# First reading of an 8192 x 8192 matrix in half strips of 256 rows by 512 columns instead of strips of 512 rows by 256 columns

## The edit

The first reading goes by half strips: a chunk is 256 rows (8 row groups) by 512 columns, again 2 MB, and four chunks make a half strip over all columns. Sums, root and g are made once per half strip, for half of the strip's rows. A piece (s, u, t) is 256 rows by 512 columns; a product over it is 256 columns wide on TensorE, and it writes one half of the bank. ScalarE sums whole groups of 512 columns, 5 to 8 of the 8 per chunk by how many pieces the chunk keeps, VectorE the rest. sum_quads adds the four partial sums itself by four accumulated products in place of VectorE's addition. LATE falls from 4 to 2 pieces; a buffer moves (y_t) and the step at which a later stage begins moves by 3.

```diff
-    CW = HB * TQ * SQ
+    HG = G // 2
+    HROWS = ROWS // 2
+    CW = B * TQ * SQ
...
-    ACT_GROUPS = 11
-    LATE = 4
+    LATE = 2
...
-    chunks1 = [(s, q, h) for s in range(STRIPS) for q in reversed(range(QS)) for h in range(2)]
+
+    chunks1 = [(s, u, q) for s in range(STRIPS) for u in range(2) for q in reversed(range(QS))]
...
+    act_groups = [{4: 8, 3: 8, 2: 7, 1: 6, 0: 5}[len(pieces_of(n))] for n in range(len(chunks1))]
+    act_upto = [sum(act_groups[:n + 1]) for n in range(len(chunks1))]
+    summed_upto = [sum(g < HG for g in act_groups[:n + 1]) for n in range(len(chunks1))]
...
+    left = {(s, u): [((s, u, t), (0, 1)) for q in reversed(range(QS)) for t in range(TQ * q, TQ * q + TQ) if t < s]
+            for s in range(STRIPS) for u in range(2)}
+    column = {}
+    for s in range(STRIPS):
+        above = [(r, u, s) for r in range(s) if kept(r, s) for u in range(2)]
+        column[s, 0] = [(p, (0,)) for p in above + [(s, 0, s)]]
+        column[s, 1] = [(p, (1,)) for p in above + [(s, 0, s)]] + [((s, 1, s), (0, 1))]
+    halves = [(s, u) for s in range(STRIPS) for u in range(2)]
+    phase1 = [i for k in halves for i in left[k] + column[k]]
...
-    at += 12
+    at += 15
...
-        raw = sb("raw", [P, RAW, G, CW])
+        raw = sb("raw", [P, RAW, HG, CW])
...
+            def sums_root_(s, u):
+                act.wait_ge(sums_full, 2 * s + u + 1)
+                for a in range(A):
+                    ins = nc.scalar.activation(root[SQ * a:SQ * a + SQ, HB * u:HB * u + HB],
+                                               pz[0][SQ * a:SQ * a + SQ, 0:HG].rearrange("p (b a) -> p a b", a=A)[:, a, :],
+                                               ACT.Sqrt)
+                ins.then_inc(sums_root, 1)
+
+            k = 0
+            for n, (s, u, q) in enumerate(chunks1):
                 act.wait_ge(raw_in[n % RAW], CHUNK_IN * (n // RAW + 1))
-                if h == 0 and q == QS - 1 and s >= 2:
-                    act.wait_ge(sums_part, s - 1)
-                for i in range(ACT_GROUPS):
-                    k = ACT_GROUPS * n + i
+                if q == QS - 1 and s >= 2:
+                    act.wait_ge(sums_full, 2 * (s - 2) + u + 1)
+                for i in range(act_groups[n]):
                     if k >= 2:
                         act.wait_ge(raw_by_act, k - 1)
                     nc.scalar.activation(discard[:, k % 2, :], raw[:, n % RAW, i, :], ACT.Copy,
-                                         accum_out=part[:, s % 2, i, 2 * q + h:2 * q + h + 1])\
+                                         accum_out=part[:, s % 2, u, i, q:q + 1])\
                         .then_inc(raw_by_act, 1)
+                    k += 1
+                    if i == 0 and n and q == QS - 1:
+                        sums_root_(*chunks1[n - 1][0:2])
...
+                if act_groups[n] < HG:
+                    nc.vector.tensor_reduce(part[:, s % 2, u, act_groups[n]:HG, q], raw[:, n % RAW, act_groups[n]:HG, :],
+                                            AX.X, ALU.add).then_inc(raw_summed, 1)
+                turn(n, pieces_of(n)[:1])
+                if n and q == QS - 1:
+                    finish_sums(*chunks1[n - 1][0:2])
+                turn(n, pieces_of(n)[1:])
                 if n == 0:
                     norm_x(0)
-                if h == 1 and q == 2 and s + 1 < STRIPS:
+                if u == 1 and q == 2 and s + 1 < STRIPS:
                     norm_x(s + 1)
+            finish_sums(STRIPS - 1, 1)
...
+            def multiply_1(i):
+
+                p, cols = phase1[i]
+                s, u, t = p
+                pe.wait_ge(piece_turned, landed[p] + 1)
+                bank = open_1[s % BANKS1]
+                if i in opens and s == BANKS1 - 1:
+                    pe.wait_ge(const_kept, 1)
+                if i in opens and s >= BANKS1:
+                    pe.wait_ge(prod_saved, saved_1[s - BANKS1])
+                groups = [b for h in cols for b in range(HB * h, HB * h + HB)]
+                for b in groups:
+                    ins = nc.tensor.matmul(bank[:, HROWS * u:HROWS * u + HROWS], g[:, t, b, :], slot(p)[:, b, :],
+                                           start=(b == groups[0] and i in opens),
+                                           stop=(b == groups[-1] and i in closes), skip_group_check=True)
+                ins.then_inc(piece_used, 1)
...
-            def sum_quads(s):
-                pe.wait_ge(sums_part, s + 1)
-                if s >= 1:
-                    pe.wait_ge(sums_root, s)
-                nc.tensor.matmul(pz[0][:, 0:G], quads[:, :, :], part_q[:, :], start=True, stop=True)\
-                    .then_inc(sums_full, 1)
-
-            for s in range(STRIPS):
-                late = max(0, len(left[s]) - LATE)
-                for p in left[s][:late]:
-                    multiply(p)
-                sum_quads(s)
-                for p in left[s][late:]:
-                    multiply(p)
-                pe.wait_ge(g_ready, s + 1)
-                for p in column[s]:
-                    multiply(p)
+            def sum_quads(s, u):
+                n = chunks1.index((s, u, 0))
+                pe.wait_ge(raw_by_act, act_upto[n])
+                if summed_upto[n]:
+                    pe.wait_ge(raw_summed, summed_upto[n])
+                if s or u:
+                    pe.wait_ge(sums_root, 2 * s + u)
+                for q in range(QS):
+                    ins = nc.tensor.matmul(pz[0][:, 0:HG], quads[:, :, :], part[:, s % 2, u, :, q],
+                                           start=(q == 0), stop=(q == QS - 1))
+                ins.then_inc(sums_full, 1)
+
+            i = 0
+            for s, u in halves:
+                for k in range(len(left[s, u])):
+                    if k == max(0, len(left[s, u]) - LATE):
+                        sum_quads(s, u)
+                    multiply_1(i)
+                    i += 1
...
+                if not left[s, u]:
+                    sum_quads(s, u)
+                pe.wait_ge(g_ready, 2 * s + u + 1)
+                for _ in column[s, u]:
+                    multiply_1(i)
+                    i += 1
...
-    first = adj.reshape(16, 4, 32, 4, 4, 4, 4, 32, 2, 2).transpose(0, 4, 8, 6, 2, 3, 1, 9, 5, 7)
+    first = adj.reshape(16, 4, 32, 2, 2, 4, 4, 4, 32, 4).transpose(0, 3, 5, 7, 2, 4, 1, 9, 6, 8)
...
-    laid["adj"] = np.ascontiguousarray(first.reshape(16, 4, 2, 128, 16, 256))
+    laid["adj"] = np.ascontiguousarray(first.reshape(16, 2, 4, 128, 8, 512))
```

More of the change, by code:

```diff
@@ L47, in kept @@
         return t <= s + KEEP[s]
-    chunks1 = [(s, q, h) for s in range(STRIPS) for q in reversed(range(QS)) for h in range(2)]
+    chunks1 = [(s, u, q) for s in range(STRIPS) for u in range(2) for q in reversed(range(QS))]
     order2 = [s for s in reversed(range(STRIPS)) if not kept(s, STRIPS - 1)]
     def pieces_of(n):
-        s, q, h = chunks1[n]
-        return [(s, t, h) for t in range(TQ * q, TQ * q + TQ) if kept(s, t)]
+        s, u, q = chunks1[n]
+        return [(s, u, t) for t in range(TQ * q, TQ * q + TQ) if kept(s, t)]
+    act_groups = [{4: 8, 3: 8, 2: 7, 1: 6, 0: 5}[len(pieces_of(n))] for n in range(len(chunks1))]
+    act_upto = [sum(act_groups[:n + 1]) for n in range(len(chunks1))]
+    summed_upto = [sum(g < HG for g in act_groups[:n + 1]) for n in range(len(chunks1))]
     phase2 = [(s, t, h) for s in order2 for t in range(STRIPS) if not kept(s, t) for h in range(2)]
@@ L65, in gnn_ffn_kernel @@
+    column = {}
[5 more added lines that the diff above has]
+    phase1 = [i for k in halves for i in left[k] + column[k]]
     N1 = len(phase1)
-    place = {p: i for i, p in enumerate(product)}
+    place = {p: i for i, (p, _) in enumerate(phase1)}
@@ L67, in ends @@
+    place.update({p: N1 + i for i, p in enumerate(phase2)})
     def ends(part):
         found = {}
-        for p in part:
-            found[p[0]] = (found.get(p[0], (p,))[0], p)
-        return found
[L74 to L77, removed]
@@ L80, in gnn_ffn_kernel @@
-    before = {s: place[(left[s] + column[s])[max(0, len(left[s]) - LATE)]] for s in range(STRIPS)}
-    slots = [("turned", k, len(product)) for k in range(SLOTS)]
+        for i, s in part:
+            found[s] = (found.get(s, (i,))[0], i)
+        return found
+    ends_1 = ends([(i, p[0]) for i, (p, _) in enumerate(phase1)])
+    ends_2 = ends([(N1 + i, p[0]) for i, p in enumerate(phase2)])
+    opens = {f for part in (ends_1, ends_2) for f, _ in part.values()}
+    closes = {l for part in (ends_1, ends_2) for _, l in part.values()}
@@ L82, in gnn_ffn_kernel @@
+    done_1 = {s: l + 1 for s, (_, l) in ends_1.items()}
+    done_2 = {s: l + 1 for s, (_, l) in ends_2.items()}
+    before, n = {}, 0
+    for s, u in halves:
+        if u == 0:
+            before[s] = n + max(0, len(left[s, u]) - LATE)
+        n += len(left[s, u]) + len(column[s, u])
+    slots = [("turned", k, N1 + len(phase2)) for k in range(SLOTS)]
     slots += [("g", s, before[s]) for s in range(0, STRIPS, 2)]
```

(63 more changed lines are left out.)

## The program it belongs to

```python
def gnn(H, A, W):            # H = layernorm(x): 8192 x 128, A = adj: 8192 x 8192, W: 128 x 128, all f32
    d = jnp.sum(A, axis=1) ** (-0.5)
    return jax.nn.relu((d[:, None] * A * d[None, :]) @ H @ W)

x = x + gnn(layernorm(x), adj, W)
x = x + ffn(layernorm(x))    # per row: argmax of router logits picks 1 of 32 small experts (128 -> 32 -> 128)
```

## Where the time went without the edit

| | |
|---|---|
| time, median of 3 runs | 1255.11 us (1254.28 to 1257.55) |
| profiled execution, its own time / its span | 1255.64 us / 1253.9 us |
| TensorE busy | 1062.9 us (85%) |
| VectorE busy | 826.6 us (66%) |
| ScalarE busy | 677.8 us (54%) |
| TensorE busy in 0:200, 200:300, 300:400, 400:750 us | 95.0, 73.2, 90.0, 350.0 us |
| granted TensorE clock in 50:150, 150:200, 200:300, 300:400, 400:750 us | 0.69, 0.80, 0.86, 0.97, 1.00 of full |
| moved by DMA in 100:150, 200:300, 300:400, 500:600 us | 402, 370, 364, 328 GB/s |
| ScalarE, sum of 128x256, one | 401 ns |
| chunks of adj, first reading | 128 of 2 MB |

### Profiler output for the unedited kernel

The page is one execution under the profiler, slowest core; times in us unless marked ns, Lnnn a source line. Parts: engine busy times, 40 slices in busy tenths (PEclk is TensorE's granted clock), DMA queues, the critical chain, the costliest instruction groups (busy, mean ns, idle before and its releaser), DMA issues.

```text
span 1253.9 us, 12459 instructions
## 1 busy us (share of the span) xinstructions
PE 1062.9 (85%) x3254; PEld 523.6 (42%) x3254; DVE 826.6 (66%) x1234; ACT 677.8 (54%) x3132; POOL 158.3 (13%) x206
## 2 busy tenths in 40 slices
PE   0103644979998999999999999999999989999997
PEld 0001211423433444444444444455555545667545
DVE  3766697697889889898898979053344473333325
ACT  6888888678787679767676756011111102223222
POOL 1000000000000000000000000052100027511474
PEclk9957767989998999999999999999999999999999
DMA  9999999899998999988778876589988849769934
GB/s 379 393 427 392 389 367 406 333 365 382 398 353 353 354 352 356 346 338 326 288 279 309 321 264 251 167 320 328 345 273 273 274 135 343 249 198 288 311 107 150
DMA packets 74088, 391.36 MB, mean 312 GB/s; under 512 B 9288, under 2 KB 29984, under 8 KB 57632
## 3 DMA queue, kind: packets, MB, share of 16 engines
q1 hardware_dynamic: 55680, 358.94, 76.3%
q0 software_dynamic: 9536, 27.32, 6.5%
q10 hardware_dynamic: 8800, 4.30, 1.2%
HBM read 372.70 MB, written 17.83 MB: 311 GB/s over the span
## 4 chain that ended last, share of the span: by engine, by line
PE 67%; DVE 14%; DMA 13%; ACT 4%; issue 1%; DVEq 0%; SPq 0%; ACTq 0%
PE bank L853 55%; DMA raw<-in_adj 13%; DVE turned L652 4%; ACT discard L529 4%; DVE part L677 3%; PE bank L984 2%; PE bank L968 2%; PE bank L953 2%; DVE g L652 2%; PE bank L942 2%; PE bank L883 1%; DVE prod L652 1%; PE bank L897 1%; PE bank L932 1%; DVE xs L637 1%
## 5 line engine op out<-in xcount | busy, mean ns | idle before, releaser
L853 PE MATMUL bank<-turned,g 128*128 128x512 f32 x1644 | 747.3, 603 | 28.1 <-DVE turned L652 27.3
L529 ACT ACTIVATE discard<-raw 128x256 bf16<-128x256 f32 x1408 | 562.8, 401 | 56.5 <-DMA raw<-in_adj 56.1
L853 PEld LDWEIGHTS bank<-turned,g 128*128 128x128 f32 x1644 | 309.2, 193 | 392.2 <-issue 346.3
L652 DVE STREAM_TRANSPOSE turned<-raw 128x1024 f32<-128x1024 f32 x259 | 303.0, 1211 | 4.2 <-PE bank L853 4.2
L529 ACT ACTIVATION_READ_ACCUMULATOR discard<-raw 128x1 f32 x1408 | 263.5, 187 | 0.0
L677 DVE TENSOR_REDUCE part<-raw 128x5 f32<-128x1280 f32 x128 | 186.9, 1465 | 78.4 <-DMA raw<-in_adj 78.3
L426 POOL DMA_DIRECT2D xs<-in_x x32 | 17.7, 552 | 882.5 <-DVE g L659 725.2
L853 PE MATMUL bank<-g 128*128 128x512 f32 x180 | 90.0, 628 | 29.0 <-DVE g L652 24.3
L853 PE MATMUL bank<-prod,g 128*128 128x512 f32 x224 | 106.3, 602 | 3.1 <-DVE prod L652 3.1
L861 PE MATMUL bank<-part_q,quads 128*128 128x16 f32 x32 | 5.7, 255 | 93.2 <-DVE part_q L684 93.2
L546 ACT ACTIVATE root<-bank 32x4 f32<-32x4 f32 x64 | 10.5, 165 | 106.8 <-PE bank L861 106.3
(11 more groups left out here) (125 smaller groups left out, 633.3 us busy)
## 6 DMA issues: line engine op xcount, KB each, us to landing
raw<-in_adj SPq DMA_DIRECT2D x128, 2048.0 KB, 8.7
turned<-in_adj_t SPq DMA_DIRECT2D x152, 512.0 KB, 5.1
xs<-in_x POOLq DMA_DIRECT2D x32, 256.0 KB, 5.8
raw<-in_pack SPq DMA_DIRECT2D x80, 80.5 KB, 3.4
y_rows<-raw POOLq DMA_DIRECT2D x20, 256.0 KB, 7.1
z_rows<-raw POOLq DMA_DIRECT2D x20, 256.0 KB, 4.5
raw<-y_rows ACTq DMA_DIRECT2D x16, 256.0 KB, 4.1
out<-prod SPq DMA_DIRECT2D x12, 256.0 KB, 3.1
```

What stands on the lines that cost most here:

```text
L529: nc.scalar.activation(discard[:, k % 2, :], raw[:, n % RAW, i, :], ACT.Copy, accum_out=part[:, s % 2, i, 2 * q + h:2 * q + h + 1])\
L652: nc.vector.transpose(dst, src[:, :, :, p[1] % TQ, :]).then_inc(piece_turned, 1)
L853: ins = nc.tensor.matmul(bank[:, :], g[:, t, HB * h + b, :], slot(p)[:, b, :], start=(b == 0 and p in opens), stop=(b == HB - 1 and p in c ...
```

## Expected

TensorE was taken as the bound: the end moves with its last supply gap and the products after it. Terms -13.5 - 4 + 7 + 9.5 = -1 us, plus a 3 us lean to the gain, gave 1251 us, range 1236 to 1265.

## Timing with the edit

New time over old: 0.9816, so faster.

The changed kernel takes 1232.68 us (median of 4 runs, 1231.85 to 1234.48) against 1255.88 us for the kernel before, run beside it. The ratio is 0.9816 (95% interval 0.9804 to 0.9828), so 23 us or 1.8% faster. Its profiled span is 1230.2 us against 1253.9 us.

What follows compares the result with a forecast made beforehand.

Steps and rivals of the forecast that it cites:

- What bounds the kernel: First reading: the end moves by when TensorE's last supply gap closes and by what the products after it cost.
- VectorE's relief: First reading, chunks with four pieces: VectorE's time falls from 6.3 to 4.8 us, which may lift supply; 0 to 8 us gained.
- Supply between 200 and 400 us: Stretch of the first reading where VectorE's lighter load may lift the supply, worth 0 to 8 us.
- The earlier order: First reading by half strips: blocks land from 3/8 of a strip instead of 5/8; 12 to 15 us less for the worst landing.
- 256-wide products: TensorE after the gap: 219 ns per 256-wide record, 8 ns more per old record, some 970 old records; 7 us lost.
- sum_quads: TensorE's path: 16 records per strip, 1.1 to 1.6 us, instead of 2 in 0.14 us; 8 to 11 us lost over eight strips.
- Root and g too late for TensorE: ScalarE or VectorE late behind the next chunk's work; TensorE idles about 1 us at most half strips: 1268 us; slower 0.30.
- A lean of 3 us for a higher clock: TensorE before the gap: clock only 0.80 to 0.97 of full, more even work should raise it; 3 us further gain.

## Looking back

### Why the prediction was right in its direction and wrong in its size

The forecast was 1251 us (range 1236 to 1265), faster at 0.47. Measured was 1232.7 us, below the range.

The main cause: the change takes most of the row summing off VectorE, and VectorE had set the pace of the first reading on the chunks that keep four blocks. Put back to VectorE's old share with everything else changed, the kernel takes 1255.06 us, as before the change; with the share moved and the strips read whole, it takes 1235.53 us. So the relief is worth 22.4 us in half strips and, against 1255.85 us for whole strips with the old share, 20.3 us in whole strips. The half-strip order is worth 2.9 us with VectorE relieved, at the edge of the noise, and 0.8 us without, within it.

Point by point:

- **What bounds the kernel: right.** From some point on TensorE hardly waits, so the end moves by when its last supply gap closes and by what the products cost. The gap closes near 295 us instead of 394 us, and the reading's last product ends 24.5 us earlier; the remaining 439 us are unchanged.
- **VectorE's relief, put at 0 to 8 us (4 in the sum): the step that failed.** It measured 20 to 22 us. The prediction had the right pair of numbers side by side, VectorE's time per chunk of four kept blocks (6.3 us; 5.9 were measured) against the chunk's transfer. But it took the transfer as 5.3 to 5.7 us, from the 370 to 400 GB/s of the kernel before. Past 150 us that rate was itself what VectorE allowed: with VectorE's old share the changed kernel too moves only 366 GB/s in 150:300, and 405 without it. With all 16 DMA engines full the changed kernel moved 427 GB/s, 4.91 us per chunk, and VectorE took 5.9 us without a pause, so it fell 1 us behind on each chunk that keeps four blocks. By the kernel's table of kept blocks these are 26 of the 64 chunks of strips 0 to 7, which makes an estimated 26 us at most before TensorE's last gap, of the order of what was measured. Even the prediction's own 0.6 to 1.0 us per chunk makes 16 to 26 us over these 26 chunks (an estimate); the term had not been multiplied out. Relieved, VectorE takes 4.6 us for such a chunk and waits for the DMA. The 427 GB/s could have been seen: the page of the kernel before has one slice of 427 GB/s between slices of 393 and 392. The Trainium skill, DMA: Bandwidth & Descriptors, section Bandwidth, gives 425 GB/s as measured for a 16 MB read on one core. This case's trace agrees: 427 GB/s over 100 us.
- **Supply between 200 and 400 us, where the relief was expected to pay: mostly.** With the relief in strips 0 to 7 alone the kernel takes 1237.9 us, so 17.1 of the 22.4 us come from the strips that are read before or about when TensorE's last gap closes. The other 5.2 us come later. The trace shows a part of them: from 295 us on TensorE waits 4.2 us instead of 1.9 us for VectorE's transposes. The rest was not isolated.
- **The earlier order, put at 12 to 15 us: somewhat over before its own cost, small net.** Half strips instead of whole ones gain 2.9 us net with VectorE relieved. They pay for a second sum_quads per strip, 0.8 us each, over some nine strips after 300 us about 7 us, so the gross worth is an estimated 10 us. With VectorE's old share it is an estimated 8 us by the same sum.
- **256-wide products, put at 7 us: over.** A record takes 216.9 ns against half of 430 ns, 1.9 ns more. The kernel before has 968 records of the first reading left after its gap closes at 394 us; for the 1,936 half as wide that is 3.7 us.
- **sum_quads, put at 8 to 11 us: about right.** Eight records take 0.79 us, so 1.6 us per strip against 0.13 us, 11.6 us over eight strips. In the kernel before, with 16 such records per strip and the scale chain (roots and g) moved off the strip's end, the time rose by 10.4 us. In the profiled execution the records cost 12.5 us, and the late chain gave back 4.4 us before the reading's last product.
- **A term that the sum did not have: supply before 150 us.** The kernel before moved 392 GB/s in 50:150. With half strips and also with whole strips, VectorE's old share put back, the new kernel moves 422 to 423. With whole strips and the old share TensorE's last gap closes at 385.6 us instead of 394.5 us, 9.0 us earlier, and this pays for that variant's costlier sum_quads and products: it takes 1255.85 us, as before the change. So this term is an estimated 9 us. The late place of the scale chain makes a part of it: put alone into the kernel before, it raised 392 to 402 GB/s.
- **Root and g too late for TensorE, the named way to a loss: did not happen.** From 300 us to the end of the first reading TensorE waits only 1.3 us for VectorE. With root and g back at the end of each half strip the kernel takes 1236.7 us: their late place is worth 4.1 us, and 4.4 us in the kernel before.
- **A lean of 3 us for a higher clock: 3.1 us are shown, in another place.** The mean granted clock rose from 0.84 to 0.93 of full in 150:300 us, that is, more of the stage at 2.4 GHz and less at 1.2 GHz, with TensorE busy 135.3 us instead of 105.3 us. In that stage TensorE waits for data in both kernels, and no worth is shown. But in the kernel before the last gap, 4.5 us long, left TensorE at a granted clock of 0.50 and then 0.68 of full, and the first 8 records after it took 6.5 us (394.54 to 401.04) instead of 3.4 us. The changed kernel has a granted clock of 1.00 from 295 us on.

ScalarE could take over the summing because one operation on 512 columns costs it less than two on 256: 616 ns against 2 x 401 ns in the profiles. So it did 31% more columns in the same busy time. It has nothing left for a chunk that keeps four blocks: 8 x 0.61 = 4.9 us, as long as the transfer. The Trainium skill, VectorE: DVE Perf Modes, section on the TRN2 errata, says that operations from SBUF pay a fixed extra cost per instruction on both ScalarE and VectorE. For ScalarE the trace agrees: 215 ns for the second 256 columns, 401 ns for the first.

What stays open: why the new chunks reach 422 GB/s in 50:150 with VectorE's old share, when the kernel before with the late scale chain reaches 402. ScalarE's shorter time per chunk at the same share (5.5 x 0.61 = 3.4 us against 11 x 0.40 = 4.4 us) is a candidate; it was not tried by itself.

### What to carry to other kernels

A transfer rate read in a stage where another engine handles every transferred chunk is not the DMA's limit. Before a rival is priced against it, take the best single slices or the DMA share near 1.0 as the limit, and compare each engine's time per chunk with that, kind of chunk by kind of chunk. The engine that does not wait between chunks of the heaviest kind (here VectorE, 5.9 us against 4.91 us) is the pacemaker there, even where its average busy share is 66%. Then multiply the difference by the number of such chunks. Moving the work to a neighbour is free as far as larger operations pay for it and the neighbour's time per chunk stays within the transfer's (here ScalarE's is just equal to it). And a finer order has to earn its own fixed costs: here an estimated 10 us of earlier products paid about 7 us of extra small sums.

### What the runs showed of the hardware that was not expected

- 427 GB/s into one core over 100 us (50:150), at a DMA engine share of 1.01, with 2 MB transfers.
- VectorE waiting 33.4 us instead of 10.3 us for the roots within 250 us cost no measurable supply (423 GB/s both in 50:200) once its load per chunk was below the transfer's time; its waits for the DMA fell by about as much (54.4 to 32.8 us).
- One wait of 4.5 us cost TensorE 3.1 us more through the clock: the granted clock was 0.50 of full in the 3.5 us after it and 0.68 in the next 4 us. With the scale chain moved, the same wait lasted 1.7 us and the clock stayed at 1.00.
